# Perceiver block on one core: the first mixture's context mean as four columns, its selection beside experts 0 to 2, and a wait per bank in linear attention

**Profiler page.** One profiled execution on the slowest core, in us unless ns is written; L12 is line 12 of the kernel. 1 busy time (PEld: TensorE's weight loads), 2 busy tenths in 40 slices (PEclk: granted clock), 3 DMA queues, 4 the chain that ended last, 5 costly groups with the idle time before them and its releaser, 6 DMA issues.

```text
span 1437.2 us, 22771 instructions
## 1 busy us (share of the span) xinstructions
PE 1348.7 (94%) x8820; PEld 998.1 (69%) x8820; DVE 732.3 (51%) x1037; ACT 638.3 (44%) x1112; POOL 419.9 (29%) x298
## 2 busy tenths in 40 slices
PE   8999999999999999999986799998989999999995
PEld 5876678767786678766444458843558789999994
DVE  5327822485326833386457535467443125665564
ACT  3226832286225842187046224412134345666663
POOL 3220012100220012010233436620027954554454
PEclk9999999999999999999998899999999999999999
DMA  6300051003300040031013201120200469999992
GB/s 241 143 1 2 15 191 48 1 2 119 134 0 1 2 166 1 8 148 35 19 40 141 117 1 60 59 117 0 99 19 1 178 233 340 348 368 357 346 353 61
DMA packets 38927, 162.12 MB, mean 113 GB/s; under 512 B 12912, under 2 KB 21232, under 8 KB 27712
## 3 DMA queue, kind: packets, MB, share of 16 engines
q1 hardware_dynamic: 32096, 153.36, 28.1%
q0 software_dynamic: 4016, 7.45, 2.1%
q10 hardware_dynamic: 2736, 0.16, 0.1%
HBM read 149.29 MB, written 17.40 MB: 116 GB/s over the span
## 4 chain that ended last, share of the span: by engine, by line
PE 57%; issue 21%; POOL 11%; DVE 7%; ACT 3%; POOLq 0%; ACTq 0%; DVEq 0%
PE ps L1532 35%; PE ps L1497 16%; POOL dU_lo L712 6%; PE ps L1583 5%; ACT arena L804 1%; POOL out L728 1%; POOL slot_rows L704 1%; POOL d_lo L682 1%; POOL u_lo L676 1%; DVE arena L1387 1%; DVE stats L1061 1%; POOL x_lo L620 1%; PE ps L1511 1%; ACT arena L809 1%; DVE amax L1243 1%
## 5 line engine op out<-in xcount | busy, mean ns | idle before, releaser
L1497 PE MATMUL ps<-arena 128*32 128x128 f32 (+3 forms) x4104 | 341.9, 331 | 13.1 <-DVE arena L1234 4.1
L1497 PEld LDWEIGHTS ps<-arena 128*32 128x32 f32 (+2 forms) x4104 | 243.6, 147 | 98.3 <-issue 75.5
L1474 DVE TENSOR_TENSOR dU_lo<-arena,dU_hi 128x1024 fp32r<-128x1024 f32 x38 | 124.6, 3280 | 94.1 <-ACT dU_hi L1006 94.1
L569 POOL TENSOR_TENSOR c_lo<-arena,c_hi 128x2048 fp32r<-128x2048 f32 x9 | 41.4, 4597 | 405.3 <-ACT c_hi L782 390.5
L1141 DVE CUSTOM_DVE_ANT_0 arena<-ps,mask 128x2048 f32<-128x2048 f32 x64 | 146.3, 2286 | 24.8 <-issue 24.8
L809 ACT ACTIVATE arena<-arena,negm 128x2048 f32<-128x2048 f32 x64 | 128.1, 2002 | 31.8 <-DVE negm L1145 31.8
L1583 PE MATMUL ps<-ident,arena 128*128 128x128 f32 x1024 | 132.2, 279 | 7.6 <-DVE arena L1123 3.1
L1123 DVE COPY arena<-ps 128x512 f32<-128x512 f32 x64 | 44.2, 691 | 178.9 <-PE ps L1532 178.9
L1583 PEld LDWEIGHTS ps<-ident,arena 128*128 128x128 f32 x1024 | 109.3, 140 | 31.7 <-issue 11.6
L804 ACT ACTIVATE arena<-ps 128x512 f32<-128x512 f32 x160 | 91.2, 590 | 48.7 <-PE ps L1583 48.4
L1532 PE MATMUL ps<-wv_hi,c_hi 128*128 128x512 f32 x256 | 102.3, 400 | 4.7 <-issue 4.7
(11 more groups left out here) (276 smaller groups left out, 2269.8 us busy)
## 6 DMA issues: line engine op xcount, KB each, us to landing
arena<-in_m SPq DMA_DIRECT2D x42, 2048.0 KB, 9.8
arena<-in_ctx SPq DMA_DIRECT2D x9, 1024.0 KB, 4.9
arena<-in_w SPq DMA_DIRECT2D x8, 1024.0 KB, 6.8
slot_rows<-in_m SPq DMA_DIRECT2D x12, 660.0 KB, 6.0
xn<-in_ctx SPq DMA_DIRECT2D x7, 1024.0 KB, 5.0
arena<-slot_rows SPq DMA_DIRECT2D x20, 264.0 KB, 12.7
arena<-in_mask SPq DMA_DIRECT2D x4, 1024.0 KB, 8.8
arena<-in_wqkv SPq DMA_DIRECT2D x1, 3072.0 KB, 16.2
```

What stands on the lines that cost most here:

```text
L1474: nc.vector.tensor_tensor(dU_lo[:, 2 * q:2 * q + 2, :], m2[s][:, 2 * q:2 * q + 2, :], dU_hi[:, 2 * q:2 * q + 2, :].bitcast(F32), ALU.subtr ...
L1497: return nc.tensor.matmul(out, lhsT, rhs, start=(k == 0), stop=(k == n - 1))
```

**Timings so far.**

| what | value |
|---|---|
| time, median of 3 (range) | 1440.89 us (1440.72 to 1441.24) |
| the profiled execution's own time | 1438.96 us |
| its span, mean granted TensorE clock | 1437.2 us, 0.983 |
| PE busy | 1348.7 us (94%) |
| DVE busy | 732.3 us (51%) |
| ACT busy | 638.3 us (44%) |
| POOL busy | 419.9 us (29%) |
| chain that ended last, by engine | PE 57%, issue 21%, POOL 11%, DVE 7%, ACT 3% |

**Task.**

```python
# layer 0, mixture of 16 experts of width 128: each expert keeps 64 of 128 tokens of each batch
scores = softmax(x @ wg + bg);  mask = one_hot(top_k(scores, 2)).sum(-2)
route = scores * mask / ((scores * mask).sum(0) + EPS_GATE) * B
seq_ids = top_k(transpose(route, (2, 0, 1)), S // 2)
h = gelu(einsum('ebld,edf->eblf', x[b_idx, seq_ids], w1) + b1)
outs = scatter_add(einsum('eblf,efd->ebld', h, w2) + b2)
z = x + outs;  ffn = (z - mean(z)) / sqrt(var(z) + LN_EPS) * gamma + beta
# layer 1, mixing: the context enters only as its mean over 2048 rows, one row of 512 per batch
part1 = einsum('bld,ed->ble', x1, W[:, :512])
part2 = einsum('bld,ed->be', ctx, W[:, 512:]) / 2048
mix = part1 + part2[:, None, :] + b
# layer 1, gated linear attention: 4 heads of 128, projections Wq, Wk, Wv of the normalised x
out = rmsnorm(gla_scan(silu(x @ Wq.T), 1 - f, x @ Wv.T, log_sigmoid(f))) @ Wo.T     # f = sigmoid(x @ Wk.T)
x = x + layernorm(...) passed through each sublayer, one after the other
```

**Modification.** The lower half of the gate stage's split `x0_lo` is computed by VectorE instead of GpSimd, and GpSimd adds beta to x later, one tile in each of the experts 2 to 5. The context means of the four batches are multiplied as four columns at once into one PSUM bank (4 x 512), VectorE adds the bias, and the rows are spread over the tokens by a product with a column of the identity, which starts the sums of the mixing; ScalarE's copies and GpSimd's two sets of adds drop out. The first down product no longer waits for the selection: TensorE runs down 0 and up 2 ahead of turning the selection, and the `b2` products follow down 1 and down 2, in banks 2 and 3. Keep-busy products ahead of the selection (6) go, those of one normalisation fall from 14 to 10. In linear attention the projection of v waits for each bank by itself.

```diff
@@ -233,7 +233,7 @@
         h0 = kb(72, 2, T)
 
         wm = kb(112, 2 * KC, D)
-        mixrow = kb(144, B, D)
+        mixrow = kb(144, D)
 
         lq, lk, lv, lo = (kb(80 + 8 * i, KC, D) for i in range(4))
         g_q, g_k, g_a, g_z = (kb(8 * i, GH, T) for i in range(4))
@@ -354,6 +354,9 @@
             return pT_dve, dve_turns(h) + on_dve.index(g) + 1
         N_CONSTS = 8
 
+
+        def added0(e, t):
+            return B * e + t + 1 + 2 * ((e >= 2) + (e >= 3))
 
         @block.sync
         def _(sp):
@@ -609,18 +612,13 @@
                                             asum[:, t, h:h + HH].unsqueeze(2).to_broadcast([P, HH, S]), ALU.mult)\
                         .then_inc(s2_norm, 1)
 
-            pool.wait_ge(affine_loaded, 16 * B + 32)
-            pool.wait_ge(xn_ready, 3 * B)
-            for t in range(B):
-                nc.gpsimd.tensor_tensor(x[:, t, :], x[:, t, :], beta, ALU.add).then_inc(beta_added, 1)
+
             def rest_x(n, hi, lo):
 
                 for k in range(0, KC, 2):
                     pool.wait_ge(x_hi_ready, n + k // 2 + 1)
                     nc.gpsimd.tensor_tensor(lo[:, k:k + 2, :], xnT[:, k:k + 2, :], hi[:, k:k + 2, :].bitcast(F32), ALU.subtract)\
                         .then_inc(x_split, 1)
-
-            rest_x(0, x0_hi, x0_lo)
 
             def rest_up0(e):
                 slot, at = e // G0 % 2, KC * (e % G0)
@@ -646,17 +644,13 @@
                 rest_hidden0(e)
                 if e < 2:
                     rest_down0(e)
-                if e == 1:
-                    pool.wait_ge(mixrow_ready, B)
-                    for t in range(B):
-                        nc.gpsimd.tensor_tensor(mixrow[:, t, :], mixrow[:, t, :], b_mix, ALU.add)\
-                            .then_inc(mixrow_ready, 1)
+                if 2 <= e < 2 + B:
+                    if e == 2:
+                        pool.wait_ge(affine_loaded, 16 * B + 32)
+                        pool.wait_ge(xn_ready, 3 * B)
+                    nc.gpsimd.tensor_tensor(x[:, e - 2, :], x[:, e - 2, :], beta, ALU.add).then_inc(beta_added, 1)
                 if 1 <= e and e + 1 < E0:
                     rest_down0(e + 1)
-            pool.wait_ge(mixrow_ready, 2 * B)
-            pool.wait_ge(xn_ready, 4 * B)
-            for t in range(B):
-                nc.gpsimd.tensor_tensor(x[:, t, :], x[:, t, :], mixrow[:, t, :], ALU.add).then_inc(x_biased, 1)
 
 
             pool.wait_ge(y0_ready, E0 * B)
@@ -918,10 +912,6 @@
                 hidden0(e)
                 if e < 2:
                     lead_down0(e)
-                if e == 1:
-                    for t in range(B):
-                        act.wait_ge(mean_mixed, t + 1)
-                        nc.scalar.activation(mixrow[:, t, :], ps[:, 4 + t, :], ACT.Copy).then_inc(mixrow_ready, 1)
                 if 1 <= e and e + 1 < E0:
                     lead_down0(e + 1)
             norm_root(3)
@@ -1278,6 +1268,10 @@
 
             normalise(2)
             xnT_half(2)
+            for k in range(0, KC, 2):
+                dve.wait_ge(x_hi_ready, k // 2 + 1)
+                nc.vector.tensor_tensor(x0_lo[:, k:k + 2, :], xnT[:, k:k + 2, :], x0_hi[:, k:k + 2, :].bitcast(F32), ALU.subtract)\
+                    .then_inc(x_split, 1)
 
             def softmax(n, bias, done, bank=0):
 
@@ -1322,6 +1316,9 @@
             link(nc.vector.tensor_scalar(den[:, :], den[:, :], float(B), None, ALU.mult))
             nc.vector.tensor_tensor(route[:, :].rearrange("p (b e) -> p b e", e=E0), masked,
                                     den[:, :].unsqueeze(1).to_broadcast([P, B, E0]), ALU.mult).then_inc(route_ready, 1)
+            dve.wait_ge(late_loaded, N_LATE)
+            dve.wait_ge(mean_mixed, 1)
+            nc.vector.tensor_tensor(mixrow[0:B, :], ps[0:B, 7, :], b_mix[0:B, :], ALU.add).then_inc(mixrow_ready, 1)
 
             dve.wait_ge(routeT_ready, 1)
             link(nc.vector.tensor_copy(work[:, 0, :], ps[0:B * E0, 3, 0:S]))
@@ -1332,14 +1329,17 @@
             dve.wait_ge(sel_ready, 1)
             link(nc.vector.tensor_copy(sel[:, :], ps[:, 2, 0:B * E0]))
 
-            for t in range(B):
-                dve.wait_ge(b2_ready, t + 1)
-                nc.vector.tensor_tensor(xn[:, t, :], xn[:, t, :], ps[:, 4 + t, :], ALU.add).then_inc(y0_added, 1)
             for e in range(E0):
+                for t in (2 * e - 4, 2 * e - 3) if e in (2, 3) else ():
+                    dve.wait_ge(b2_ready, t + 1)
+                    dve.wait_ge(y0_added, added0(e - 1, t))
+                    nc.vector.tensor_tensor(xn[:, t, :], xn[:, t, :], ps[:, 2 + t % 2, :], ALU.add).then_inc(y0_added, 1)
                 for t in range(B):
                     dve.wait_ge(y0_ready, B * e + t + 1)
-
-                    dve.wait_ge(y0_added, B * e + t + 1)
+                    if e in (2, 3):
+                        dve.wait_ge(y0_added, max(added0(e - 1, t), added0(e - 1, B - 1) + (2 if t // 2 == e - 2 else 0)))
+                    elif e >= 1:
+                        dve.wait_ge(y0_added, added0(e - 1, t))
                     nc.vector.scalar_tensor_tensor(out=xn[:, t, :], in0=ps[:, 4 + t, :], scalar=sel[:, E0 * t + e:E0 * t + e + 1],
                                                    in1=xn[:, t, :], op0=ALU.mult, op1=ALU.add).then_inc(y0_added, 1)
             dve.wait_ge(y0_added, B * E0 + B)
@@ -1367,7 +1367,7 @@
 
             normalise(4)
             xnT_half(3)
-            add_rows(5, mix_ready, 4, B, 3 * B, 3 * B)
+            add_rows(5, mix_ready, 4, B, 3 * B, 0)
 
 
             normalise(5)
@@ -1504,7 +1504,7 @@
 
             def transposed_rows(stage):
 
-                keep_busy((0, 3, 3, 14, 3, 3)[stage], 0)
+                keep_busy((0, 3, 3, 10, 3, 3)[stage], 0)
                 for t in range(B):
                     pe.wait_ge(xn_ready, B * stage + t + 1)
                     for k in range(KC):
@@ -1645,6 +1645,8 @@
             def project(src, w, bank0, ready, free=None):
 
                 for t in range(B):
+                    if free is not None:
+                        pe.wait_ge(free, t + 1)
                     for k in range(KC):
                         ins = mm(ps[:, bank0 + t, :], src[:, k, S * t:S * t + S], w[:, k, :], k, KC)
                     ins.then_inc(ready, 1)
@@ -1765,7 +1767,8 @@
                 pe.wait_ge(h_split, e + 1)
                 for t in range(B):
 
-                    pe.wait_ge(y0_added, B * e + t + 1)
+                    if e >= 1:
+                        pe.wait_ge(y0_added, added0(e - 1, t))
                     mm3(ps[:, 4 + t, :], [lambda k, h_=h_: h_[:, e % 2, S * t:S * t + S] for h_ in (h0_hi, h0_lo)],
                         [lambda k, w=w: w[:, e % 2, :] for w in (d0_hi, d0_lo)], 1).then_inc(y0_ready, 1)
 
@@ -1774,29 +1777,34 @@
             up0(1)
             pe.wait_ge(mean_ready, 1)
             pe.wait_ge(wm_loaded, 16)
-            for t in range(B):
-                for k in range(KC):
-                    ins = mm(ps[:, 4 + t, :], ctxmean[:, B * k + t:B * k + t + 1].to_broadcast([P, P]), wm[:, KC + k, :], k, KC)
-                ins.then_inc(mean_mixed, 1)
+            for k in range(KC):
+                ins = mm(ps[0:B, 7, :], ctxmean[:, B * k:B * k + B], wm[:, KC + k, :], k, KC)
+            ins.then_inc(mean_mixed, 1)
             pe.wait_ge(route_ready, 1)
             nc.tensor.transpose(ps[0:B * E0, 3, 0:S], route[:, :], ident[:, :]).then_inc(routeT_ready, 1)
-            keep_busy(6, 2)
-            pe.wait_ge(selT_ready, 1)
-            nc.tensor.transpose(ps[:, 2, 0:B * E0], selT[:, :], ident[0:B * E0, 0:B * E0]).then_inc(sel_ready, 1)
-            pe.wait_ge(affine_loaded, 16 * B + 32)
-            pe.wait_ge(mixrow_ready, B)
-            for t in range(B):
-                mm(ps[:, 4 + t, :], selT[:, :], b2blk[0:B * E0, t, :], 0, 1).then_inc(b2_ready, 1)
+            pe.wait_ge(mixrow_ready, 1)
             for e in range(E0):
                 down0(e)
+                if e == 1:
+                    pe.wait_ge(affine_loaded, 16 * B + 32)
+                if e in (1, 2):
+                    for t in (2 * e - 2, 2 * e - 1):
+                        pe.wait_ge(y0_added, 1 if e == 1 else added0(1, B - 1) + t - 1)
+                        mm(ps[:, 2 + t % 2, :], selT[:, :], b2blk[0:B * E0, t, :], 0, 1).then_inc(b2_ready, 1)
                 if e + 2 < E0:
                     up0(e + 2)
-
-
+                if e == 0:
+                    pe.wait_ge(selT_ready, 1)
+                    nc.tensor.transpose(ps[:, 2, 0:B * E0], selT[:, :], ident[0:B * E0, 0:B * E0]).then_inc(sel_ready, 1)
+
+
+            pe.wait_ge(y0_added, B * E0 + B)
+            for t in range(B):
+                mm(ps[:, 4 + t, :], ident[0:B, t:t + 1].to_broadcast([B, P]), mixrow[0:B, :], 0, 2)
             transposed_rows(3)
             for t in range(B):
                 for k in range(KC):
-                    ins = mm(ps[:, 4 + t, :], xnT[:, k, S * t:S * t + S], wm[:, k, :], k, KC)
```

(4 more changed lines are left out.)

**After the run.** Run time went down by 1.5%.

The changed kernel takes 1419.86 us (median of 4 runs, 1419.37 to 1420.18) against 1441.07 us (median of 4, 1440.72 to 1443.1): 0.985 of the time, 95% interval 0.9833 to 0.9867. It is faster by 21.2 us, 6 us less than forecast, and 1.4 us above the range. The two profiled executions lie 19.6 us apart, 1438.96 and 1419.37 us.

What follows compares the result with a forecast made beforehand. The prediction took TensorE's path, serial where the change acts, as the bound: 19 to 21 us up to the mixing plus 7.4 in linear attention, summed as 27 us, gave 1413.8 us, range 1410.5 to 1418.5.

Steps and rivals of the forecast that it cites:

- The split on VectorE: Gate stage: splitting x on idle VectorE lets expert products follow the logits at once, about 5 us; first 24 matmuls 5.5 to 7.5.
- The mean as four columns: Context mean ahead of the experts: four products cost 3.4 us, not sixteen in 13.73; first down product at 830.3 to 832.4.
- The selection beside the experts: Early experts: selection runs beside 24 matmuls of 5.5 us; about 2 us stall stays, bias products still cost 3.50 us.
- slow stretch near the selection: Risk outside the sum: another pause near the selection with slow matmuls behind it eats 2 to 4 us.
- The way to slower that the forecast named: VectorE's adds halt TensorE, matmuls at half rate through six experts, costing 33 us: about 1447; chance of slower 0.02.
- The spread of the row: Under the normalisation ahead of the mixing: spreading the row replaces four keep-busy products and changes the time by nothing.
- Linear attention: v's projection: waiting per bank removes TensorE's 4.04 us pause and the slow start of sixteen products, 7.4 us.

**Why the prediction was wrong in its size.**

The forecast was 1413.8 us, range 1410.5 to 1418.5; the change brought 1441.07 us to 1419.86 us. The way to the gain was right, one step was wrong, and one was too small.

**The main cause of the 21.2 us.** Two stretches of TensorE's path got shorter. Ahead of the experts, TensorE reaches the first down product at 832.5 us in place of 856.9. Of these 24.4 us some 4.6 come from GpSimd being rid of the split of x and of the adds of beta there, 10.2 from the context mean as four products and not sixteen, and 9.3 from neither waiting for the selection nor adding the bias rows there, of which 8.4 were given back among the experts (below). In linear attention, v's projection no longer stands for 4.04 us, and its slow start is gone: 7.4. Two of these were tested by putting the cost back: with the mean's product run four times over the kernel took 1431.1 us, 11.2 more, and its trace has the mean 10.3 us longer; with v's projection waiting for all banks again it took 1428.0 us, 8.2 more, and its trace has linear attention's scores 5.7 us later against the first mixing product. The 4.6 us of the split were not put back in a run of their own; they are read from the two traces.

**The split on VectorE: held, with a new wait.** The forecast had the up products follow the logits, at 820.5 and not 825.57; they started at 820.99, 0.99 us behind logits that ended a little earlier than before. What they waited for was no longer x, which VectorE had split by 819.7, but the low half of the first expert's weights, which GpSimd finished at 820.85. Their 24 matmuls took 7.16 us, near the slow end of the 5.5 to 7.5 expected: although TensorE had stood only 0.99 us, the granted clock was 0.58 in the stretch 820 to 824.

**The mean as four columns: held.** 3.4 us were expected from sixteen products in 13.73 us, and 3.54 measured. The first down product was expected at 830.3 to 832.4 and came at 832.52, just behind the late end, because the up products started 0.5 us late and ran slowly.

**The selection beside the experts: too small a loss.** The lead, by which the changed kernel is ahead of the kernel before, is 24.4 us at the first down product. The forecast took 5.5 us off it (2 for a stall of TensorE until the selection is through, 3.5 for the four bias products) and had a slow stretch near the selection as its own risk, of 2 to 4 us, outside the sum. In the profiled execution 8.4 us went: the first two down products start 7.9 us apart where 24 matmuls take 5.4 (2.5 us of stall), the bias products cost 3.8, and down product 1 takes 4.58 us and not 2.7 (1.9 us). Of that last part some 1.6 us are the low clock: in four traces with the clock at 1.00 there, down product 1 took about 3.0. The low clock showed in two of the five traces in which TensorE stands 0.69 and 1.2 us around the turning of the selection. So the lead at the last add of the mixture was 16.0 us and not 19 to 21. With the selection put ahead of the first down product again, behind keep-busy products, the kernel took 1423.3 us, with executions from 1420.6 to 1427.7; by the traces, which compare the way from the mean to the end of down product 1, hiding 5.5 us of products behind the selection is worth only about 2 to 4 us. The way to slower that the forecast named, VectorE's adds halting TensorE through six experts, did not show: behind the last bias products 288 matmuls took 65.50 us, 0.227 each, the usual rate.

**The spread of the row "replaces four keep-busy products: nothing": this step failed.** The spread is four products that copy each batch's row of the mean over its tokens. The forecast counted products, and a product over 4 of 128 rows was taken for a keep-busy product. They do take the same time at full clock (3.69 us for four 4-row products, 3.70 for four with 128 rows), but during and behind the 4-row ones the granted clock fell to 0.50, so spread and keep-busy products together lasted 15.8 us in place of 12. They outlasted VectorE's normalisation, which had set the end of this stage, and the mixing started 19.41 us after the last add, where it had been 16.25. With the row spread by products over all 128 rows, the other rows zero, in the same place and behind the same pause, the clock stayed at 1.00, the stage took 16.25 us, and the kernel took 1417.2 us, inside the range. Without these 3.16 us the changed kernel would by this estimate have taken 1416.7 us (1419.86 less 3.16). They are not the whole miss: without the 1.6 us of low clock in down product 1 the time, 1418.3 by the same estimate, would just have been inside the range too.

The Trainium skill, on the page "TensorE: Matmul & The Clock Gate", section "Why this matters for your kernels", says that a single product with a small contraction takes the time of a full one; the 3.69 and 3.70 us agree with it. The same section of the Trainium skill puts drops of throughput down to TensorE standing between bursts; here the pause was the same 0.84 us with and without the drop, and the rows in use told the two apart, so for this place the measurement decides.

**Linear attention: held.** 7.4 us were expected. From the first mixing product to linear attention's scores it was 69.85 us before and 62.47 after, 7.38 less; v's sixteen products took 13.90 us, near the 13.7 expected.

The sum of the shortfall, in the traces: about 1 us at the first down product against the middle of its range, 2.9 behind the selection (8.4 and not 5.5), 3.2 in the spread: 7 of the 27 us. By the medians 6 us were missing; the two profiled executions lie 19.6 us apart, the medians 21.2.

**What to carry to other kernels.**

Work that fills TensorE's time while another engine sets the pace isn't free by count: here the granted clock fell to 0.50 with products over 4 of 128 rows, the filler outlasted what it was to cover, and the stage took 3.16 us longer. When a product of few rows is put into such a place, look at the granted clock of the stretch behind it, or try it over all 128 rows with zeros, which took no longer here (3.70 us against 3.69) and kept the clock in the one trace that has it. When work is put beside a wait, price the end of the wait too: here TensorE stalled 2.5 us at the first PSUM bank instead, and of 5.5 us some 2 to 4 were gained.

**What the hardware showed that was not expected.**

The four spread products, with 4 of 128 rows in use, came with the low clock, during them or right behind them, in all six traces that have them. In five of these, where the keep-busy products come behind the spread, the stage from the last add of the mixture to the mixing took 17.76 to 21.11 us; in the sixth, with the keep-busy products ahead of it, 17.50. With 128 rows it was 16.25, in one trace, and in the kernel before, which has no spread, 16.25. The context mean's four products, which read all 128 rows and write 4, did not bring it: the granted clock stayed at 1.00 during and behind them (828 to 838 in the changed kernel).

Behind pauses of 0.69 and 1.2 us around the turning of the selection, with a small transpose between them, the clock fell in two executions and held in three. The next twelve matmuls took 1.6 us longer where it fell (4.5 us and not 2.9), and one trace does not tell which it will be; what decides it stays open.
